# Expert results of the first layer: scatter by token replaced by a store in slot order and a gather inside attention

**Profile.** One profiled execution on the slowest core, in us unless ns is written; L12 is line 12 of the kernel. 1 busy time (PEld: TensorE's weight loads), 2 busy tenths in 40 slices (PEclk: granted clock), 3 DMA queues, 4 the chain that ended last, 5 costly groups with the idle time before them and its releaser, 6 DMA issues. The chain is left out here.

```text
span 1612.5 us, 29111 instructions
## 1 busy us (share of the span) xinstructions
PE 1272.3 (79%) x7751; PEld 886.0 (55%) x7807; DVE 1010.3 (63%) x3125; ACT 766.3 (48%) x1474; POOL 834.0 (52%) x929
## 2 busy tenths in 40 slices
PE   1796993989999547989889898678795499999941
PEld 1353552888888523545545454335453488888821
DVE  5879210545555369999999996578721255555549
ACT  1311110656666427888888888321110266666600
POOL 2048775567766524344443442107877467777710
PEclk9998997999999858999999999789898699999975
DMA  9842843656666331110101000002293466666568
GB/s 355 331 183 74 345 156 123 180 175 198 197 200 192 119 126 47 33 52 26 52 26 52 26 0 2 1 1 92 101 368 134 129 189 198 198 198 201 178 225 322
DMA packets 119171, 234.08 MB, mean 145 GB/s; under 512 B 17616, under 2 KB 75600, under 8 KB 117456
## 3 DMA queue, kind: packets, MB, share of 16 engines
q1 hardware_dynamic: 81584, 142.37, 27.8%
q0 software_dynamic: 30720, 84.98, 14.4%
q10 hardware_dynamic: 6816, 6.12, 1.1%
HBM read 118.32 MB, written 115.08 MB: 145 GB/s over the span
## 5 line engine op out<-in xcount | busy, mean ns | idle before, releaser
L652 POOL DMA_INDIRECT results<-e_y,e_dest x384 | 372.8, 971 | 181.8 <-issue 98.6
L245 POOL DMA_INDIRECT sorted_x<-r_xn,rows x256 | 276.4, 1080 | 202.0 <-issue 83.2
L482 PE MATMUL r_p_lg<-up,sup 128*128 128x512 f32 (+1 forms) x480 | 222.8, 621 | 22.2 <-DVE r_hT L261 22.2
L686 PE MATMUL e_p_u<-up,e_xT 128*128 x1536 | 207.9, 279 | 0.0
L679 PE MATMUL e_p_x<-ident,e_xt 128*128 128x128 f32 x768 | 120.2, 281 | 106.4 <-DMA e_xt<-sorted_x 65.0
L702 PE MATMUL e_p_y<-dn,e_hT 128*128 x768 | 201.4, 386 | 0.0
L686 PEld LDWEIGHTS e_p_u<-up,e_xT 128*128 128x128 f32 x1536 | 191.4, 196 | 0.7 <-issue 0.6
L748 DVE TENSOR_TENSOR e_h<-e_sg,e_p_u 128x128 f32<-128x128 f32 x192 | 55.3, 288 | 204.5 <-ACT e_sg L722 204.5
L1142 DVE TENSOR_REDUCE a_mx<-a_p_s 128x2 f32<-128x512 f32 x256 | 171.9, 681 | 10.0 <-PE a_p_s L1397 8.4
L718 ACT ACTIVATE e_xT<-e_p_x 128x512 f32<-128x512 f32 x192 | 113.9, 593 | 126.6 <-PE e_p_x L679 126.4
L482 PEld LDWEIGHTS r_p_lg<-up,sup 128*128 128x128 f32 x480 | 94.9, 200 | 140.6 <-issue 110.6
(11 more groups left out here) (194 smaller groups left out, 2224.5 us busy)
## 6 DMA issues: line engine op xcount, KB each, us to landing
e_xt<-sorted_x SPq DMA_DIRECT2D x192, 264.0 KB, 3.0
sorted_x<-dn SPq DMA_DIRECT2D x99, 256.0 KB, 2.1
a_yk<-results SPq DMA_DIRECT2D x32, 512.0 KB, 4.1
c_yk<-results SPq DMA_DIRECT2D x16, 1024.0 KB, 7.5
dn<-in_dn SPq DMA_DIRECT2D x2, 4096.0 KB, 13.7
up<-in_up SPq DMA_DIRECT2D x2, 4096.0 KB, 24.0
up<-in_up SPq DMA_DIRECT2D x8, 1024.0 KB, 15.8
results<-e_y,e_dest POOLq DMA_INDIRECT x384
```

Of the source, the lines that this page charges most:

```text
L245: pool.indirect_dma_start(io.sorted_x[:, :], bass.IndirectOffsetOnAxis(ap=st.rows[:, k, t:t + 1], axis=0), xn[:, t, :], None).then_inc(sca ...
L482: last = nc.tensor.matmul(dst[c % 2][:, :], st.sup[:, kc, w, c * P:(c + 1) * P], xnT[:, ds(g * GW + kc * GT * P, GT * P)], start=(kc == 0) ...
L652: pool.indirect_dma_start(io.results[:, :], bass.IndirectOffsetOnAxis(ap=dest[:, i:i + 1], axis=0), y[p % 4][:, j, :], None).then_inc(y_ou ...
L686: last = nc.tensor.matmul(p_u[c2][:, j * P:(j + 1) * P], xT[c2][:, j, c, :], st.up[:, ds(at[j] + c * 2 * F, 2 * F)], start=(c == 0), stop= ...
```

**Old kernel.**

| what | value |
|---|---|
| median of 3 runs | 1614.63 us (1609.95 to 1615.33) |
| span of the profiled execution | 1612.5 us |
| busy PE / DVE / ACT / POOL, of the span | 79% / 63% / 48% / 52% |
| scatters of expert results, both layers (L652, GpSimd) | 384, 971 ns each |
| load of one pair's slots (264 KB), issue to landing | 3.0 us |
| load of one token tile's four rows in attention (512 KB), issue to landing | 4.1 us |

**Computes.**

```python
logits = flat @ router_w
_, topk_idx = jax.lax.top_k(logits + router_bias, K)          # K = 4
g = jax.nn.silu(jnp.einsum('nd,edf->nef', flat, wg))
u = jnp.einsum('nd,edf->nef', flat, wu)
routed = jnp.einsum('ne,nef,efd->nd', comb, g * u, wd)
```

**Modification.** In the first FFN layer (`scatters` false) GpSimd stores each pair's rows by one plain DMA in slot order; VectorE no longer works out `dest`, and SyncE's loads of `xt` wait for TensorE's transposes and not for `dest`. In attention the SyncE loads are gone: GpSimd issues four indirect gathers of 128 rows for each tile, eight a batch, half of them at the start of its stage and half after `place_v`, one stage ahead of `combine`; its loop is written out. The second FFN layer is as before.

```diff
@@ -579,6 +579,7 @@
 
     n = f"e{layer}_"
     m = Mem(nc)
+    scatters = layer == 1
     with m.stack:
         xt = [m.sb(n + f"xt{i}", [P, 2, XW]) for i in range(4)]
         xT = [m.sb(n + f"xT{i}", [P, 2, KC, P]) for i in range(2)]
@@ -611,6 +612,7 @@
         dest_ready = m.sem(n + "dest_ready")
         block = m.stack.enter_context(nc.Block())
         src = io.sorted_x.rearrange("(i j p) d -> i p j d", j=2, p=P)
+        slots_out = io.results[0:NX * P, :].rearrange("(i j p) d -> i p j d", j=2, p=P)
 
 
 
@@ -632,27 +634,42 @@
         def _(sp):
             def load(s, q):
                 if not isinstance(s, int) or s >= 4:
-                    sp.wait_ge(dest_ready, s - 4 + 1)
+                    if scatters:
+                        sp.wait_ge(dest_ready, s - 4 + 1)
+                    else:
+                        sp.wait_ge(xT_done, s - 4 + 3)
                 sp.dma_start(xt[q][:, :, :], src[ds(s, 1), :, :, :].rearrange("i p j d -> p (i j) d")).then_inc(x_in[q], 16)
 
             for s in range(4):
                 load(s, s)
-            with sp.Fori(0, NPAIR // 4 - 1) as i:
-                for q in range(4):
-                    load(4 * i + 4 + q, q)
+            if scatters:
+                with sp.Fori(0, NPAIR // 4 - 1) as i:
+                    for q in range(4):
+                        load(4 * i + 4 + q, q)
+            else:
+                with sp.Fori(0, NPAIR // 4 - 1) as i:
+                    for q in range(4):
+                        load(4 * i + 4 + q, q)
 
         @block.gpsimd
         def _(pool):
 
-            for p in range(NPAIR):
-                pool.wait_ge(dest_ready, p + 1)
-                pool.wait_ge(y_ready, p + 1)
-                for j in range(2):
-                    i = 2 * p + j
-                    pool.indirect_dma_start(io.results[:, :], bass.IndirectOffsetOnAxis(ap=dest[:, i:i + 1], axis=0),
-                                            y[p % 4][:, j, :], None).then_inc(y_out[p % 4], 16)
-            for q in range(4):
-                pool.wait_ge(y_out[q], NPAIR // 4 * 2 * 16)
+            if scatters:
+                for p in range(NPAIR):
+                    pool.wait_ge(dest_ready, p + 1)
+                    pool.wait_ge(y_ready, p + 1)
+                    for j in range(2):
+                        i = 2 * p + j
+                        pool.indirect_dma_start(io.results[:, :], bass.IndirectOffsetOnAxis(ap=dest[:, i:i + 1], axis=0),
+                                                y[p % 4][:, j, :], None).then_inc(y_out[p % 4], 16)
+                for q in range(4):
+                    pool.wait_ge(y_out[q], NPAIR // 4 * 2 * 16)
+            else:
+                for p in range(NPAIR):
+                    pool.wait_ge(y_ready, p + 1)
+                    pool.dma_start(slots_out[p, :, :, :], y[p % 4][:, :, :]).then_inc(y_out[p % 4], 16)
+                for q in range(4):
+                    pool.wait_ge(y_out[q], NPAIR // 4 * 16)
 
         @block.tensor
         def _(pe):
@@ -730,7 +747,7 @@
                     p, c2 = s - 3, 1 - b
                     act.wait_ge(down_done, p + 3)
                     if not isinstance(p, int) or p >= 4:
-                        act.wait_ge(y_out[(q - 3) % 4], (p - (q - 3) % 4) * 8)
+                        act.wait_ge(y_out[(q - 3) % 4], (p - (q - 3) % 4) * (8 if scatters else 4))
                     nc.scalar.activation(y[(q - 3) % 4][:, :, :], p_y[c2][:, :, :], ACT.Copy).then_inc(y_ready, 1)
 
             steps(act, stage, 3)
@@ -748,7 +765,7 @@
                     nc.vector.tensor_tensor(h[c2][:, :, :], sg[c2][:, :, :],
                                             p_u[c2][:, 0:2 * P].rearrange("p (j f) -> p j f", j=2)[:, :, F:2 * F],
                                             ALU.mult).then_inc(h_done, 1)
-                if live[0]:
+                if live[0] and scatters:
 
                     v.wait_ge(xT_done, s + 3)
                     spare = st.spare_rows[:, ds(2 * s, 2)]
@@ -1019,21 +1036,6 @@
 
             return (s, k - LAG) if k >= LAG else (s - 1, k - LAG + UNITS)
 
-        @block.sync
-        def _(sp):
-            def take(b, par):
-
-                wait(sp, combined, TB * K * (b - 1))
-                for j in range(TB):
-                    sp.dma_start(yk[TB * par + j][:, :, :], io.token_results[ds(TB * b + j, 1), :, :].rearrange("o p (k d) -> p (o k) d", k=K))\
-                        .then_inc(got[TB * par + j], 16)
-
-            take(0, 0)
-            take(1, 1)
-            with sp.Fori(0, B // 2 - 1) as i:
-                for par in range(2):
-                    take(2 * i + 2 + par, par)
-
         @block.gpsimd
         def _(pool):
             pool.memset(power[:, :], -0.5).then_inc(power_ready, 1)
@@ -1111,7 +1113,20 @@
                                        in1=one[:, :].unsqueeze(1).unsqueeze(1).broadcast_to([P, TB, NKV, HD]), op=ALU.mult)\
                         .then_inc(v_placed, 1)
 
+            def take(b, par, ks):
+
+                if there(b):
+                    if ks[0] == 0:
+                        wait(pool, combined, TB * K * (b - 1))
+                    for k in ks:
+                        for j in range(TB):
+                            t = TB * b + j
+                            pool.indirect_dma_start(yk[TB * par + j][:, k, :], None, io.results[0:NX * P, :],
+                                                    bass.IndirectOffsetOnAxis(ap=st.rows[:, k, t:t + 1], axis=0))\
+                                .then_inc(got[TB * par + j], 16)
+
             def stage(s, par):
+                take(s + 3, 1 - par, (0, 1))
                 add_turned(s + 1, 0)
                 first_rest(s + 1, 0)
                 add_turned(s + 1, 1)
@@ -1120,10 +1135,12 @@
                 third_parts(s + 1, 1)
                 root(s + 2)
                 place_v(s + 1, 1 - par)
+                take(s + 3, 1 - par, (2, 3))
                 if par:
                     out_root(s - 2)
 
-            all_steps(pool, stage)
+            for s in range(-3, B + 2):
+                stage(s, s % 2)
 
         @block.vector
         def _(v):
@@ -1182,7 +1199,7 @@
                             if k:
                                 v.wait_ge(combined, before - TB + j + 1)
                             else:
-                                v.wait_ge(got[TB * par + j], (b - par) * 8 + 16)
+                                v.wait_ge(got[TB * par + j], (b - par) * 8 * K + 16 * K)
                             nc.vector.scalar_tensor_tensor(X[:, ds(t * D, D)], yk[TB * par + j][:, k, :], st.comb_t(t, k),
                                                            X[:, ds(t * D, D)], ALU.mult, ALU.add).then_inc(combined, 1)
```

**Forecast.** The prediction took TensorE to bound the expert stage and VectorE attention; 1614.6 - 6 (tail) + 52 (late rows) + 9 (start) gave about 1670 us; it predicted 1668 us, range 1630 to 1702, with 0.84 for slower.

**Effect.** Slower: a run takes 2.9% more time than it did.

Four runs of the changed kernel took 1657.27 to 1664.62 us, median 1658.62; four of the kernel before took 1609.09 to 1615.33 us, median 1612.29. The ratio is 1.0286 (95% interval 1.0257 to 1.0316): the change made the kernel 46 us slower.

A forecast was written before the change was run, and what follows sets the result against it.

The forecast's parts named there:

- VectorE would wait for late rows: Attention: gathers after place_v land at about 784.0 us, wanted at 780.28; VectorE stalls some 3.7 us in 14 stages, 52 us.
- The pace and the landing of a gather: Attention: four gathers at a scatter's pace (0.96 us, 0.30 issue) need 5.0 us, the last landing an estimated 2 us later.
- the first half of the gathers: Attention: these fall into GpSimd's idle 7.74 us ahead of L1051 and cost little.
- the 96 expert steps would stay as they are: Expert stage: TensorE is the limit, busy 18.07 of 20 us, so lighter GpSimd and VectorE work leaves the steps unchanged.
- The tail: End of the expert stage: one plain store per pair replaces GpSimd's backlog of scatters, ending some 6 us earlier.
- The start of attention: Attention's start: eight gathers for the first batch and eight for the second cost about 9 us more.
- The way to the other side that the prediction named: Scatters hold back 96 expert steps, which shrink 0.25 us each; gathers land in time: about 1595 us; 0.12 faster by over 0.3%.

The follow-up runs named there:

- the expert part alone: The changed kernel with attention put back to SyncE's loads, keeping plain stores in slot order and no row numbers: 1593.34 us, ratio 0.9852 against the kernel before.

**Why the forecast held in size, and which of its steps did not.**

**The outcome and its cause.** The kernel became 46 us slower (1612.29 to 1658.62 us) because half of each batch's gathers was put behind GpSimd's placing of v, which is too late: in the stage around 820 us VectorE wants the rows 3.5 us after that placing ends, and the last of them is there after 6.9. Moving those four gathers into a wait of GpSimd's earlier in the stage brought the kernel from 1658.62 to 1616.75 us, and attention's main stretch, from VectorE's first maximum of the scores to its last, from 457.9 to 407.4 us (399.1 before the change). Against this loss stand 22 us that the expert stage gained: with the plain stores and without the row numbers, but with attention as before, the kernel took 1593.34 us.

**That VectorE would wait for late rows.** It does, in all 14 stages, as was forecast from the distance between the end of the placing of v and VectorE's first addition. The term was mis-sized in its parts: 3.7 us a stage were forecast, and the trace shows 39.7 / 14 = 2.8 us of waiting for rows. The distances came as forecast (3.4 us until VectorE wants the rows and about 7 until the last is there; 3.5 and 6.9 measured), but VectorE does not wait for the last gather: it adds for the batch's first tile as soon as that tile's rows are in, and stood 2.26 and 0.72 us. Yet the stretch grew by 58.8 / 14 = 4.2 us a stage. The rest is a train of smaller losses: VectorE waits 8.6 us more for TensorE's projections of q and k (1.3 to 9.9 us) and 3.2 us more for scores (8.4 to 11.6), and its additions of rows take 67.8 instead of 63.6 us. With the four gathers moved the first and the last of these went back, to 1.3 and 64.1 us; the wait for scores stayed at 11.1. TensorE stands behind VectorE's maxima meanwhile (its matmuls of the scores waited 49.8 us for them instead of 13.7) and its granted clock over the stretch is 0.93 instead of 0.99. The forecast's 52 us for the stretch came close to the measured 58.8 with too much in the wait and nothing for these further losses.

**The pace and the landing of a gather.** The pace of a scatter was carried over, 0.96 us with 0.30 us of issue, and the gathers kept it (0.95 and 0.30). They landed 2.8 us after their issue (median; 2.7 to 4.2), which is 1.9 us after the instruction's end, and 2 us were forecast. The Trainium skill, on its page "DMA: Bandwidth & Descriptors", section "Anatomy of one DMA — SWDGE (gpsimd) path", gives about 2.0 us fixed plus the bytes over 436 thousand a microsecond; for 128 KB that makes an estimate of 2.3 us. The measured 2.8 us is longer, and it decides.

**That the first half of the gathers, which fell into GpSimd's idle time ahead of q and k, costs little.** This holds only as long as the second half does its harm. With every gather issued in the same places but for the next batch, so that its rows came a stage earlier, VectorE's wait for rows was gone, but only 32.3 of the 58.8 us came back (1641.92 us in all): ScalarE then waited 48.3 us for GpSimd's q and k, against 13.7 before the change. Four gathers, about 5 us, fit into the 7.7 us that GpSimd stood idle there; eight of them in a row, about 10 us, do not.

**That the 96 expert steps would stay as they are.** This step failed. TensorE was named the limit, and so neither GpSimd's nor VectorE's lighter load was given a price; yet the time from the first to the last expert result fell from 256.9 to 243.8 us, 13.0 us. With the stores plain but the row numbers still worked out in every step, and the loads waiting for them, the steps kept their old length and the kernel took 1611.62 us; with both gone and attention as before it took 1593.34 us. So VectorE's five small operations, or the wait on them, cost 13 us in a stage where VectorE is idle almost half the time. The traces show the loss on TensorE, in two halves. Eleven gaps after every eighth step make 21.1 us before and 14.8 after, 6.3 us less. And four times before, never after, TensorE's granted clock fell to 1.2 of 2.4 GHz within 1.2 us of the end of such a gap, which made the eight steps behind it 1.66 us longer each time, 6.6 us in all. Operations and wait were not tried apart; but a load was issued at least 8.8 us ahead of its step and landed after 3.2 us at most, and no wait of TensorE between 300 and 525 us names a load, so the loads' wait did not hold TensorE directly. How VectorE's operations would lengthen the gap the profile doesn't show; that stays open.

**The tail and the start.** The tail, from the last expert result to attention, gained 9.4 us (16.0 to 6.6), where 6 were forecast from the backlog of scatters alone. The backlog gave that: GpSimd's last scatter ended 7.2 us after the last result, its last store 1.0 us after. The other 3.3 us came from there to attention's first instruction on GpSimd (8.9 to 5.6 us), which had no term. The start of attention, from there to the first maximum, lost 7.8 us, where 9 were forecast for the gathers of the first two batches.

**The sum.** Forecast were -6 us for the tail, +52 for the late rows and +9 for the start; the profiled executions show -22.2 up to attention (13.0 in the steps, the tail's 9.4, and 0.2 the other way ahead of the first result), +58.8, +7.8, and +5.9 in the unchanged rest. That the total came out near, +50.3 against +55, is in part luck: the gain was underrated by 16 us and the late rows by 7, the rest's 6 us had no term, and these partly cancel. The way to the other side that the prediction named, scatters holding back the 96 steps by 0.25 us each and rows landing in time, half came true: the steps shrank by 0.14 us each, but not for the scatters, as the kernel with plain stores and the row numbers kept shows, and the rows were late.

**What to carry to other kernels.**

An engine with much idle time in total may still have too little where new work is put: compare the new work's length, its landing included, with the gap at that place in the timeline, from the event that frees the engine to the one that needs the result. When such a delay is taken away, look at once for the next one behind it: here eight gathers in a row held up first VectorE's rows and then ScalarE's q and k, and splitting them over two gaps removed nearly all of both. And small work on an engine that is not the limit may be worth taking away all the same: TensorE, 90% busy, had gaps, and with that work, or the wait on it, they were longer and four of them were followed by a stretch at half the clock.

**What the runs showed of the hardware.**

A plain store of a pair's 256 KB took GpSimd 0.72 us of its time and landed after 3.1 us (median), where two scatters of 128 rows each took 2 x 0.96 us and 0.30 us of issue ahead of each: the plain form costs GpSimd less than a third for the same rows. TensorE's granted clock went with its gaps in the expert stage. Before the change, with gaps of 1.8 to 2.1 us after most bodies of eight steps, it fell to 1.2 GHz four times, and with the row numbers kept five times, each time within 1.3 us after a gap of 1.93 us or more. With gaps of at most 1.43 us it stayed at 2.4 GHz in all eleven stretches of 20 us from 300 to 520 us, after the change and with the expert part alone. In order of time the gap came first; but a gap of 2.06 us, at 371.7 us of the kernel before, was followed by no fall, and what decides it the runs don't tell.
